# ScalarE and VectorE gather keys and values two steps ahead in a block-sparse attention loop

**Profile.** The page is one execution under the profiler, slowest core; times in us unless marked ns, Lnnn a source line. Parts: engine busy times, 40 slices in busy tenths (PEclk is TensorE's granted clock), DMA queues, the critical chain, the costliest instruction groups (busy, mean ns, idle before and its releaser), DMA issues.

```text
span 10206.2 us, 191259 instructions
## 1 busy us (share of the span) xinstructions
PE 8750.6 (86%) x58476; PEld 5955.0 (58%) x58476; DVE 4846.5 (47%) x11779; ACT 3512.1 (34%) x8599; POOL 3205.7 (31%) x8100
## 2 busy tenths in 40 slices
PE   8978898788987889888898888988889888898888
PEld 5555565555655556555565555656556555565555
DVE  4454444544445444554445544455444554445544
ACT  1144421444214442144421444214442144421444
POOL 2323333233332333223232233323323233232332
PEclk9966699666996669966699666996669966699666
DMA  2111121111211112121121211212112121121211
GB/s 89 58 35 28 40 79 58 36 27 42 77 58 36 27 42 76 58 37 27 45 73 58 37 27 47 71 58 38 27 49 69 58 38 27 51 67 58 40 25 55
DMA packets 828759, 497.65 MB, mean 49 GB/s; under 512 B 591312, under 2 KB 788112, under 8 KB 825424
## 3 DMA queue, kind: packets, MB, share of 16 engines
q1 hardware_dynamic: 827728, 485.16, 18.3%
HBM read 68.68 MB, written 33.55 MB: 10 GB/s over the span
## 4 chain that ended last, share of the span: by engine, by line
PE 59%; issue 21%; DVE 8%; DMA 3%; POOL 3%; ACT 2%; SPq 1%; POOLq 1%; ACTq 1%; DVEq 0%
PE PS L607 11%; PE PS L792 9%; PE PS L803 8%; PE PS L814 7%; PE PS L667 7%; DVE arena L1187 4%; DMA arena<-arena 3%; PE PS L624 3%; PE PS L756 3%; PE PS L647 3%; PE PS L881 2%; DVE arena L1100 1%; PE PS L690 1%; ACT arena L950 1%; PE PS L692 1%
## 5 line engine op out<-in xcount | busy, mean ns | idle before, releaser
L950 ACT ACTIVATE arena<-PS 128x384 f32<-128x384 f32 (+5 forms) x3552 | 1459.5, 439 | 3612.4 <-PE PS L803 1470.0
L545 POOL COPY arena<-arena 64x129 f32 x6144 | 1510.6, 288 | 1743.4 <-PE PS L814 1480.5
L792 PE MATMUL PS<-arena 64*64 64x192 f32 x8192 | 940.0, 547 | 762.9 <-issue 319.5
L607 PE MATMUL PS<-arena 128*128 128x256 f32 x6144 | 1362.0, 380 | 44.2 <-DMA arena<-arena 41.6
L607 PEld LDWEIGHTS PS<-arena 128*128 128x128 f32 x6144 | 1157.3, 189 | 270.3 <-issue 91.3
L485 POOL TENSOR_TENSOR arena<-arena 128x512 f32<-128x512 f32 x768 | 804.4, 1069 | 1491.7 <-PE PS L607 1477.2
L1100 DVE COPY arena<-PS 64x260 f32<-64x260 f32 (+2 forms) x1272 | 633.9, 514 | 1291.5 <-PE PS L607 526.7
L1308 DVE TENSOR_REDUCE SM<-PS 128x1 f32<-128x384 f32 x1024 | 570.5, 557 | 1080.4 <-PE PS L792 1080.4
L1100 DVE COPY arena<-arena 64x129 f32 x4096 | 680.2, 229 | 799.7 <-issue 799.6
L814 PEld LDWEIGHTS PS<-arena 128*64 128x64 f32 x12288 | 740.7, 220 | 328.6 <-issue 328.6
L814 PE MATMUL PS<-arena 128*64 128x65 f32 x12288 | 929.5, 323 | 0.0
(11 more groups left out here) (102 smaller groups left out, 9932.5 us busy)
## 6 DMA issues: line engine op xcount, KB each, us to landing
arena<-arena SPq DMA_DIRECT2D x1792, 128.0 KB, 3.2
arena<-arena SPq DMA_DIRECT2D x768, 144.5 KB
BUF<-in_x SPq DMA_DIRECT2D x18, 2048.0 KB, 11.4
arena<-arena SPq DMA_DIRECT2D x2048, 16.2 KB, 3.3
out<-BUF SPq DMA_DIRECT2D x64, 512.0 KB, 2.6
arena<-in_taps SPq DMA_DIRECT2D x96, 288.0 KB, 3.6
W<-in_w SPq DMA_DIRECT2D x2, 768.0 KB, 5.7
WP<-in_wp SPq DMA_DIRECT2D x1, 512.0 KB, 5.1
```

The costliest lines, as they stand in the source:

```text
L545: last = pool.tensor_copy(G[p % GD][0:D, j // 3, j % 3, :], KVB[0:D, bass.ds(off, KVW)])
L607: last = nc.tensor.matmul(bank(i)[:, a * 256:(a + 1) * 256], lhsT=TW[n % 2][:, a * CH + k * P:a * CH + (k + 1) * P], rhs=src[:, k // 2:k / ...
L792: last = nc.tensor.matmul(PS[D * blk:D * (blk + 1), 2 * (p % 2) + side, 0:3 * D], lhsT=(lower, upper)[side][:, cols], rhs=G[p % GD][rows, ...
L950: return nc.scalar.activation(o, i, ACT.Copy)
```

**Old kernel.**

| what | value |
|---|---|
| runs | 10221.36 us median of 3 (10219.02 to 10221.4) |
| profiled execution | 10208.09 us; span from first to last instruction 10206.2 us |
| busy, share of the span | PE 86%, PEld 58%, DVE 47%, ACT 34%, POOL 31% |
| chain that ended last | PE 59%, issue 21%, DVE 8%, DMA 3%, POOL 3% |
| mean granted TensorE clock | 0.783 of 2.4 GHz |

**Task.**

```python
qb, kb = qr.mean(axis=3), kr.mean(axis=3)              # 64 blocks of 64 tokens, 4 heads of 64
_, lut = top_k(einsum('bhnd,bhmd->bhnm', qb, kb), 6)   # six key blocks for each query block
kg, vg = kr[lut], vr[lut]                              # gathered blocks
p = softmax(einsum('bhnqd,bhnkd->bhnqk', qr, kg) * scale)
o_s = einsum('bhnqk,bhnkd->bhnqd', p, vg)
o = o_s + linear_attention_over_the_blocks_not_chosen(...)
x = x + einsum('oc,bcl->bol', out_w, o)
```

**Change tried.** A constant LEAD = 2 is new. Each of the two gather functions loses its register load, which becomes a function of its own. Ahead of the loop both engines now gather two steps instead of one. In step p ScalarE does store_probs(p - 1), the register load of p + 2, exp(p), and the copies of p + 2; VectorE does the register load of p + 2, maxima(p), the copies of p + 2. The condition on the buffers is unchanged, so the copies of p + 2 wait for apply(p - 2), which is the last thing that PE does in step p; before, the copies of p + 1 waited for apply(p - 3), of the step before. GpSimd, PE and SP keep their instructions.

```diff
+LEAD = 2
...
+                            def load_offsets(p):
+                                act.load(act_regs, pair_offsets(hl, p)[:, :, 3:4])
+
                             def gather(p):
-                                act.load(act_regs, pair_offsets(hl, p)[:, :, 3:4])
                                 if p >= GD:
                                     act.wait_ge(s_o, hd * NP + (p - GD + 1))
...
-                            gather(0)
+                            for p in range(LEAD):
+                                load_offsets(p)
+                                gather(p)
                             for p in range(NP + 1):
-                                if p + 1 < NP:
-                                    gather(p + 1)
                                 if p >= 1:
                                     store_probs(p - 1)
+                                if p + LEAD < NP:
+                                    load_offsets(p + LEAD)
                                 if p < NP:
                                     exp(p)
+                                if p + LEAD < NP:
+                                    gather(p + LEAD)
...
+                            def load_offsets(p):
+                                dve.load(dve_regs, pair_offsets(hl, p)[:, :, 4:6])
+
                             def gather(p):
-                                dve.load(dve_regs, pair_offsets(hl, p)[:, :, 4:6])
...
-                            gather(0)
+                            for p in range(LEAD):
+                                load_offsets(p)
+                                gather(p)
                             for p in range(NP):
+                                if p + LEAD < NP:
+                                    load_offsets(p + LEAD)
                                 maxima(p)
-                                if p + 1 < NP:
-                                    gather(p + 1)
+                                if p + LEAD < NP:
+                                    gather(p + LEAD)
                                 if p >= 6 and p % 4 == 2:
                                     normalise((p - 6) // 4)
```

**Outcome.** Change in run time: -6.7%.

The changed kernel takes 9539.67 us (median of 4 runs, 9531.03 to 9545.91) against 10221.38 us: a ratio of 0.9333, 95% interval 0.9317 to 0.9349. The prediction was 9580 in 9420 to 9800. The profiled execution took 9540.7 us, its span 9538.9 (before 10206.2), its mean granted clock 0.898 (before 0.783).

What follows compares the result with a forecast made beforehand. Bound before: a 2.97 us ring through VectorE's register load. With steps of 2.40, 17.2 + 3.0 + 0.8 less 1.1 leaves 20.0 us a head, 640 off 10208, plus 13 to the median: 9580 us, range 9420 to 9800.

Steps and rivals of the forecast that it cites:

- The ring through VectorE's load: Attention loop before: scores, VectorE's register load, dispatch, copies and waits make 2.97 of the 2.99 us step.
- GpSimd's ring of 2.30: Attention loop after: GpSimd's load and six copies, 2.15 us plus 0.15 for a wait, bound the step if the clock rises.
- The rival with a ring of 2.20: Attention loop: GpSimd's ring shorter than estimated and clock always high, step 2.20 us, 9360 us; chance 5%.
- The mix of clock: Attention loop after: TensorE's clock two thirds high, one third low, giving a step of 2.40 us.
- the 0.39 gap: PE's 0.39 us of "issue" before each step's scores, taken as all that separates the loop from its gapless, high-clock end.
- Longer loads: GpSimd's ring: three longer register loads of 0.37 us a head cost 1.1 us.
- Start and tail: Loop's ends in each head: start up to scores 4 saves 3.0 us, tail 0.8 if the clock is up.
- VectorE's narrow cover: VectorE's load ahead of the maxima is narrowly hidden by PE's step; late by an average 0.05 to 0.15 us a step.
- The port: Rival: GpSimd's six copies stand still while VectorE's run; two steps take 2.73 us each at least, 9870 us; chance 7%.
- Slower by GpSimd's load: Rival: GpSimd's register load grows to 3.4 us, step 4.3, kernel 1090 us slower, 11300 us; chance 3%.
- nothing: Rival: the wait for apply holds VectorE's maxima as long as the load did, step 3.0 us, 10220 us; chance 3%.
- The sum: Per head: 17.2 us from steps 4 to 31, plus 3.0 and 0.8, less 1.1: 20.0, for 32 heads 640 us.

Runs made afterwards that it cites:

- e12: The kernel before with ScalarE's part of the change alone, VectorE's order as before: 10218 us, ratio 1.0006.
- e2: The kernel before with VectorE's register load moved ahead of the maxima, still one step of lead: 9582 us, ratio 0.9379.
- e8: The kernel before with VectorE's load alone made as two runs of four registers: 9626 us, ratio 0.9415.
- e9: The changed kernel with a second GpSimd register load per step, of two registers that two copies use: 10080 us, ratio 0.9866 to the kernel before.
- e4: The changed kernel with GpSimd loading eight registers per step and still using six: 9495 us, ratio 0.9286 to the kernel before.
- e1: The changed kernel with LEAD = 1 in place of two: 10878 us, ratio 1.0645 to the kernel before.
- e3: The changed kernel with two steps of lead but register loads put back behind exp and the maxima: 9529 us, ratio 0.9327 to the kernel before.
- e6: The changed kernel with GpSimd and VectorE each loading two runs of four registers: 9394 us, ratio 0.9191 to the kernel before.
- e11: The changed kernel with SP turning 11 blocks ahead of each part of q instead of 16: 9546 us, ratio 0.9344 to the kernel before.

**Why the prediction was right.**

*The ring through VectorE's load* was the bound before: e12, which leaves it, gains nothing, and e2 and e8, which only move or shorten the load, gain 639 and 595 us. (The parts of the ring add up to 2.96, not 2.97.)

*GpSimd's ring of 2.30.* Measured 2.31. The 0.15 estimated for the wait was right: from the end of the load to the first offset GpSimd takes 0.19 us in the loop, and 0.03 at a head's start, where it waits for nobody (medians). The chain, the 687 waits for its copies and e9 show that this ring bounds. The rival with a ring of 2.20 is out. What the prediction did not see is how near the next one stood: VectorE's ring of 2.10 (e4).

*The mix of clock.* Forecast two thirds high and a step of 2.40; the trace has 0.90, which is four fifths high, a median step of 2.36 and a mean of 2.40. The two thirds were a guess that no row carried, so that the step came out on 2.40 is partly luck. The idea that the 0.39 gap was all that kept the level down agrees with the runs: every loop with a step of 2.85 or more has 0.50 in the third head (before, e1, e9, e12), every loop with 2.51 or less has 0.80 or more. Over all 32 heads the ranges are 0.50 to 0.63 and 0.78 to 1.00. No run holds the step and changes the gap alone, so the gap as the cause is argued and not shown. The Trainium skill says in "TensorE: Matmul & The Clock Gate", section "What's actually happening", that sustained activity releases the throttle. The direction agrees, but the loop doesn't stay at the high level throughout, 0.90 and not 1.00.

*Longer loads.* I took three a head with .37 each, a size read from ScalarE's loads. Behind a head's first load, six of GpSimd's are longer, most of them by 0.21 to 0.37, 1.7 us a head and not 1.1. The mean of steps 4 to 31 came out as 2.40 with them, where my terms make 2.44: the larger share of the high level takes 0.04 off a step by those terms and the longer loads put 0.02 on, two small errors of opposite sign.

*Start and tail.* Scores 4 start 9.68 us behind scores 0, not 12.24: 2.56 where I had 3.0. This is the term that was mis-sized. From the third head's first steps:

```profile
930.16 0.98 DVE L1107 COPY arena<-arena 64x129 f32 x4 [0.91 <-issue]
...
931.39 0.92 PE L793 MATMUL PS<-arena 64*64 64x192 f32 x8 [0.84 <-DVE arena L1107]
...
936.79 0.92 PE L793 MATMUL PS<-arena 64*64 64x192 f32 x8
```

VectorE's second copies collide with GpSimd's (0.98), so the second scores come 1.77 behind the first and not 1.5, and the fourth come 3.02 behind the third, at the 0.50 of this stretch. The tail lost 0.85 against 0.8. Over all heads the start lost 2.70 and the tail 1.09.

*VectorE's narrow cover.* The groups of the transposes and of VectorE's copies in the whole run (columns as in the earlier trace rows):

```profile
L1107 DVE COPY arena<-arena 64x129 f32 x4096 | 786.4, 254 | 442.4 <-PE PS L815 217.2 <-issue 202.0
...
L804 PE MATMUL PS<-CST,arena 128*128 128x128 f32 x3072 | 654.9, 330 | 152.2 <-ACT arena L1060 145.9
```

The transposes wait 145.9 us for exp (6.5 before), 0.15 a step, the upper end of the estimate. The maxima start 0.71 us behind the end of the scores in the step shown above (953.44 and 954.15), where it was 0.05: the load now stands between, as the prediction's sign had it. With two steps of lead it makes no difference where the load stands (e3).

*The port.* VectorE's four copies take 0.80 to 0.98 beside GpSimd's, whose six have a median of 1.48 (1.47 before); a tenth of those take 1.54 or more. So VectorE gives way, as the earlier trace rows had it, and the rival in which GpSimd stands still falls. It is not free for all that: in e4 it lengthens VectorE's ring, which is the next bound. The exclusive lock that "SBUF — State Buffer", section "SBUF: two separate sides", of the Trainium skill describes would have GpSimd wait too, where VectorE is first; no run here shows GpSimd held up for the length of VectorE's copies.

*Slower by GpSimd's load* and *nothing* fall by the median load of 1.411 and by the result. The remark that SP does not bind above steps of about 2.2 held: two steps of a head are long by it in e6, with a step of 1.97, one in e4, with 2.18, and e11 gains nothing at 2.36.

*The sum.* 20.0 us a head forecast (the terms add up to 19.9), 21.0 measured: steps 4 to 31 gave 17.6 where 16.1 was forecast with the longer loads, the start 0.4 less. Of the 40 us between 9580 and the measured time the heads make 27; the other 13 are the allowance for a profiled execution below the median, which this time lay 1 us above it.

**What to carry to other kernels.**

Ask of every wait in a software pipeline what stands behind it in program order: one register load moved ahead of a wait, or made shorter, gave nine tenths of what two steps of lead gave, and a copy moved behind a wait in the same change cost more than that as long as the lead was one. Work out the ring of every engine, since the time after an edit goes by the next longest one, here 2.31, 2.10 and (by a bound not looked for) 1.95 us in turn. Where TensorE runs at its low level with a gap in each step, closing the gap may bring the higher level with it, and a step that grows above the low level's own work (2.60 here) may lose both again (e9).

**What the runs showed of the hardware.**

In these runs a register load's time goes by the form of what it reads, not by the count of registers: six in two runs of three took 1.411 us, four in two runs of two 0.987, two in two runs of one 0.476, but eight in two runs of four 0.587 on GpSimd and 0.624 on VectorE. Reading two registers too many took 0.82 us off GpSimd's load, and 0.18 off the step, as VectorE's ring came next. And VectorE's copies went from 0.64 to between 0.93 and 1.02 us for four in e4, when GpSimd copied at the same time; GpSimd's six took 1.47 there in the median.
